# DLRM tower: all picked ids spread ahead of the first pick, the second table unit loaded ahead of the dense features

**Profile.** The page is one execution under the profiler, slowest core; times in us unless marked ns, Lnnn a source line. Parts: engine busy times, 40 slices in busy tenths (PEclk is TensorE's granted clock), DMA queues, the critical chain, the costliest instruction groups (busy, mean ns, idle before and its releaser), DMA issues.

```text
span 124.9 us, 2147 instructions
## 1 busy us (share of the span) xinstructions
PE 107.3 (86%) x726; PEld 93.9 (75%) x726; DVE 66.0 (53%) x206; ACT 81.5 (65%) x232; POOL 74.5 (60%) x81
## 2 busy tenths in 40 slices
PE   5999659799999998893899995899986399898693
PEld 5698347588888887793899993799984299897591
DVE  1493389999969930698033675042583005693011
ACT  4534498789798935999634779944789627684020
POOL 2787878978787777777777777777777300001000
PEclk9999976999999999999999999999999999999999
DMA  1899844168993121212221212221212200000000
GB/s 46 237 277 305 225 135 131 70 167 192 349 383 104 50 58 42 66 47 63 57 65 42 68 42 63 57 65 47 66 42 66 58 5 0 0 0 7 15 0 1
DMA packets 7417, 11.58 MB, mean 93 GB/s; under 512 B 2293, under 2 KB 3477, under 8 KB 7406
## 3 DMA queue, kind: packets, MB, share of 16 engines
q1 hardware_dynamic: 5070, 6.72, 18.2%
q0 software_dynamic: 2336, 4.73, 13.8%
HBM read 11.23 MB, written 0.00 MB: 90 GB/s over the span
## 4 chain that ended last, share of the span: by engine, by line
POOL 58%; issue 18%; PE 10%; DMA 5%; DVE 5%; SPq 1%; ACT 0%
POOL rows L238 58%; DVE gram L266 4%; PE ps L592 3%; PE ps_g L563 3%; PE ps_g L592 2%; DMA rows<-tbl,ids_sb 2%; PE ps_g L609 2%; DMA gram<-side 2%; DMA ids_sb<-ids 1%; SPq L183 1%; DVE side L268 1%; PE ps_t L541 0%; SPq L188 0%; PE ps L622 0%; DVE h L339 0%
## 5 line engine op out<-in xcount | busy, mean ns | idle before, releaser
L238 POOL DMA_INDIRECT rows<-tbl,ids_sb x72 | 73.1, 1015 | 23.2 <-issue 21.3
L266 DVE COPY gram<-ps_g 26x32 f32<-26x32 f32 x128 | 23.4, 182 | 37.6 <-PE ps_g L563 35.4
L563 PE MATMUL ps_g<-xt 128*122 128x108 f32 x256 | 30.0, 272 | 1.9 <-ACT side L268 0.6
L266 ACT COPY gram<-ps_g 26x32 f32<-26x32 f32 x128 | 22.7, 178 | 13.0 <-PE ps_g L563 11.2
L563 PEld LDWEIGHTS ps_g<-xt 128*122 128x122 f32 x256 | 28.4, 187 | 3.0 <-DVE side L268 1.6
L526 PE MATMUL ps_g<-masks,table_hi 125*128 125x512 f32 x56 | 23.4, 418 | 3.6 <-DVE masks L287 3.6
L528 PE MATMUL ps_g<-masks,table_lo 125*128 125x512 f32 x56 | 22.8, 407 | 0.0
L382 ACT COPY xt<-ps_t 128x512 f32<-128x512 f32 (+1 forms) x20 | 18.9, 985 | 3.9 <-PE ps_t L541 3.8
L287 DVE TENSOR_SCALAR masks<-pick_ids,row_no 125x1024 fp32r<-125x1024 f32 x28 | 19.7, 756 | 0.1
L526 PEld LDWEIGHTS ps_g<-masks,table_hi 125*128 125x128 f32 x56 | 11.1, 198 | 6.4 <-issue 4.2
L541 PE MATMUL ps_t<-ident,rows 128*128 128x128 f32 x72 | 11.2, 275 | 3.5 <-DMA rows<-tbl,ids_sb 1.8
(11 more groups left out here) (54 smaller groups left out, 84.8 us busy)
## 6 DMA issues: line engine op xcount, KB each, us to landing
table<-tbl SPq DMA_DIRECT2D x16, 224.0 KB
rows<-tbl,ids_sb POOLq DMA_INDIRECT x72, 2.6
w_sb<-w_pairs SPq DMA_DIRECT2D x1, 1024.0 KB, 8.6
h<-w_dense SPq DMA_DIRECT2D x1, 512.0 KB, 5.4
w_sb<-w SPq DMA_DIRECT2D x1, 512.0 KB, 8.9
table<-tbl SPq DMA_DIRECT2D x16, 26.0 KB
dense_sb<-dense SPq DMA_DIRECT2D x1, 256.0 KB, 4.1
gram<-side SPq DMA_DIRECT2D x12, 15.0 KB
```

The costliest lines, as they stand in the source:

```text
L238: pool.indirect_dma_start(out=rows[:, step % RING, f - a, :], out_offset=None, in_=tables[f], in_offset=bass.IndirectOffsetOnAxis(ap=ids_s ...
L266: copy(gram[Q * q:Q * q + NF - 1, t % 2, :, s0:s0 + PART].rearrange("p c (k s) -> p c k s", s=GB), block_j[0:NF - 1, G0 + q::NQ])
L563: last = pe.matmul(ps_g[0:MG, part % 2, i // GB, c:c + NQ * NF], xt[:, t, s].rearrange("p j f -> p (j f)")[:, 0:MG], xt[:, t, s, :, 0:NF], ...
```

**Timings so far.**

- time, median of 3 runs: 126.68 us (126.66 to 126.98)
- time of the profiled execution: 126.69 us
- its span: 124.9 us
- PE busy: 107.3 us (86%)
- ACT busy: 81.5 us (65%)
- POOL busy: 74.5 us (60%)
- DVE busy: 66.0 us (53%)
- chain that ended last: POOL 58%, issue 18%, PE 10%, DMA 5%, DVE 5%

**Task.**

```python
e = jnp.stack([tbl_f[ids[:, f]] for f in range(26)], axis=1)      # 512 x 26 x 128
combined = jnp.concatenate([dense[:, None, :], e], axis=1)        # 512 x 27 x 128
inter = jnp.einsum('bfd,bgd->bfg', combined, combined)
iu0, iu1 = np.triu_indices(27, k=1)
h = jnp.concatenate([dense, inter[:, iu0, iu1], dense], axis=1)   # 512 x 607
h = jnp.maximum(h @ W_top1 + b_top1, 0.0)                         # 512
h = jnp.maximum(h @ W_top2 + b_top2, 0.0)                         # 256
y = h @ W_top3
```

**Modification.** Ids 6 and 7 are spread right after id 5, ahead of the first pick, and the five warming matmuls before the dense transposes are gone. Table unit 1 is issued ahead of the dense features. The dense transposes come after the second pick (`u == 1`), and ScalarE's copies of them after its `hi(2)`, with `hi(1)` after the first `last_mask`. VectorE sets the pads of `xt` and `gram` after the masks of unit 3 rather than of unit 1.

```diff
             load_unit(0)
+            load_unit(1)
             sp.dma_start(dense_sb[:], dense.rearrange("(t p) d -> p t d", p=P)).then_inc(dense_in, 16)
-            for u in range(1, UNITS):
+            for u in range(2, UNITS):
                 load_unit(u)
...
                 for c in range(first, end):
                     mask(k, c)
-                if u == 1:
+                if u == 3:
                     dve.memset(xt[:].rearrange("p t s j f -> p (t s j) f")[:, :, NF:Q], 0.0)
                     dve.memset(gram[:], 1.0).then_inc(pads_ready, 1)
...
             hi(0)
-            hi(1)
             keep_ids(4)
             keep_ids(6)
             act.wait_ge(row_no_ready, 2)
             last_mask(0)
-
-            act.wait_ge(transposed, 1)
-            act.copy(dense_t[:], ps_t[:, 0])
-            for t in range(TILES):
-                last = act.copy(xt[:, t, :, :, 0].rearrange("p s j -> p j s"),
-                                ps_t[:, 0, t].rearrange("p (j s) -> p j s", j=NQ))
-            last.then_inc(xt_ready, 1)
+            hi(1)
             for u in range(UNITS):
                 if u + 2 < UNITS:
                     hi(u + 2)
+                if u == 0:
+                    act.wait_ge(transposed, 1)
+                    act.copy(dense_t[:], ps_t[:, 0])
+                    for t in range(TILES):
+                        last = act.copy(xt[:, t, :, :, 0].rearrange("p s j -> p j s"),
+                                        ps_t[:, 0, t].rearrange("p (j s) -> p j s", j=NQ))
+                    last.then_inc(xt_ready, 1)
...
             spread_ids(5)
-            for i in range(WARM_AGAIN):
-                pe.matmul(ps_g[:, 0, 0, 0:P], ident[:], ident[:], start=True, stop=True)
-            pe.wait_ge(dense_in, 16)
-            for t in range(TILES):
-                last = pe.transpose(ps_t[:, 0, t], dense_sb[:, t], ident[:])
-            last.then_inc(transposed, 1)
+            pe.wait_ge(pick_ids_act, 3)
+            spread_ids(6)
+            spread_ids(7)
...
                 if u == 0:
                     pick_first()
-                    pe.wait_ge(pick_ids_act, 3)
-                    spread_ids(6)
-                    spread_ids(7)
                 else:
                     pick(u)
+                if u == 1:
+                    pe.wait_ge(dense_in, 16)
+                    for t in range(TILES):
+                        last = pe.transpose(ps_t[:, 0, t], dense_sb[:, t], ident[:])
+                    last.then_inc(transposed, 1)
                 if u in TURN_AFTER:
```

More of the change, by code:

```diff
@@ L24 @@
 WARM = 4
-WARM_AGAIN = 5
 def pair_layout(nf):
```

**Estimate beforehand.** The prediction took GpSimd's row of 72 gathers to set the end. It summed 126.7 - 0.3 (gathers) + 1.7 (clock) = 128.1 us and predicted 128.0 us, range 125.5 to 129.3.

**Effect.** The edit cost 2.3% of the run time.

| | before | after |
|---|---|---|
| time, median | 126.68 us (126.66 to 126.98) | 129.92 us (128.83 to 130.09) |
| ratio, 95% interval | | 1.0232 (1.0173 to 1.0291) |
| span of the profiled execution | 124.9 us | 128.1 us |
| start of the last gather | 97.03 us | 98.50 us |
| start of the last transposes | 99.69 us | 101.07 us |

The change makes the kernel slower by 2.3%, 3.2 us. In the two profiled executions this splits without a rest at the last transposes: they come 1.4 us later, and the work behind them takes 1.8 us longer.

What follows compares the result with a forecast made beforehand.

Steps and rivals of the forecast that it cites:

- The gathers set the end: GpSimd's 72 gathers: the last begins at 97.0 us, TensorE waits 1.84 us for it, and the remaining 25.2 us depend on it.
- The gathers gain 0.3 us, give or take 1: GpSimd's gathers stretch by 5.1 us, 1.8 in one under the gram memset and next subtraction; expected gain 0.3 us.
- TensorE begins the products 3 us earlier: First tile on TensorE: ids 6 and 7 spread early and memsets moved start products about 3 us earlier, without moving the gathers.
- The wait at the fifth pick: TensorE at the fifth pick: a wait on the memsets gives back some of its gain; no size given.
- The longer idling may put the clock down, for 1.7 us: Idling before the last two transpose groups starts the tail near 1.2 GHz, costing 1.7 us; a little likelier than not.

**Why the prediction was wrong.**

The forecast was 128.0 us with a range up to 129.3; the change took the kernel from 126.68 to 129.92 us. The direction was right and the size was not.

The main cause of the slowdown is TensorE's clock in the tail. The changed kernel waits 2.70 us and 1.31 us for gathered rows with one group of transposes in between, and within the first of these waits the granted clock falls to 0.50, the 1.2 GHz level; before, at the same place, the clock was 1.00. From the last transposes to the end it then takes 27.0 us instead of 25.2. With matmuls of no use placed in those two waits the clock stayed at 1.00, the tail took 25.1 us and the kernel 127.48 us instead of 129.92. The rest, a ratio of 1.0072 (1.0042 to 1.0102) to the kernel before or 0.8 to 0.9 us, is the gathers and, for 0.1 to 0.2 us, the extra matmuls themselves.

The low clock is not the changed kernel's alone. On the two chips where the experiments ran, the kernel before took 128.6 to 129.5 us in 10 of 23 executions, at a mean granted clock of 0.960 to 0.973. None of these was profiled, so that the clock fell at the same place is likely and not shown. What the change did is to make the fall regular: all nine executions with its waits unfilled (four of the changed kernel, four with the memsets put back, one with the subtractions cut) had a mean clock of 0.959 to 0.973, and the three profiled ones had the fall ahead of the last transposes. With the waits filled none of 16 took more than 128.01 us, on a chip where 7 of 16 executions of the kernel before took 128.6 us or more. So the 2.3% hold against executions of the kernel before that kept their clock; against the ten others, whose median is 128.98 us, the changed kernel is 0.9 us slower, which is about what the gathers cost.

- **The gathers set the end.** Right. The last gather began 1.47 us later and the last transposes 1.38 us later. With a GpSimd operation added to the kernel before, 0.71 us of delay at the last gather made 0.6 us at the end of the span (125.5 against 124.9 us).
- **The gathers gain 0.3 us, give or take 1.** This is the step that failed. In the profile they lost 1.4 us. I looked at the one gather that lay under the memset of `gram` and the next subtraction, and that one did not change (2.73 us before, 2.68 us after). What changed was how many others met a subtraction of 1.2 us, and where in it. In both profiles every gather of more than 1.1 us that began under a subtraction ended 0.80 to 0.83 us after it: four before, which lost 2.0 us together, and five after, which lost 3.2 us. The costliest is the gather of 1.95 us at 20.66 us, where the subtraction began 0.09 us ahead of it. In the kernel with the waits filled, whose code is the same up to there, the subtraction began at 20.72 us and the gather took 0.94 us. With the subtractions cut to one column the stretching of all gathers fell from 6.6 to 2.8 us, and the last began at 94.85 us. So the term is real and has a spread of about a microsecond between executions, from start times that differ by a tenth. The four executions of the changed kernel, 128.83 to 130.09 us, fit that. Part of the loss is not chance: with the waits filled, the kernel with the memsets at their new place took 127.48 us (six executions, none below 127.22) and the one with them back at their old place 126.92 us (ten, none above 127.11), and only 0.1 to 0.2 us of that may be the two extra matmuls that the first has more. The range of 1 us was too tight as well as centred on the wrong side.
- **TensorE begins the products 3 us earlier.** It was 1.1 us. The wait at the fifth pick, which the forecast named but did not price, is 2.46 us: VectorE's memset of `xt` (2.19 us) and of `gram` (0.91 us) now lie between TensorE and its masks. The clock behind that wait was 0.50 for 3.1 us, at a stage where matmuls lead. With the memsets back at their old place the products began about 2.4 us earlier than that. None of it reaches the end, since the gathers are waited for behind it.
- **The longer idling may put the clock down, for 1.7 us.** Right in kind: 1.8 us in the profile, and 2.4 us by the medians with and without the filled waits, a part of which is the gathers' chance. That the size came so near is partly luck. The forecast took half of a low stretch of 3.5 us that begins with the tail. The stretch lasted 6.8 us, from 98.4 to 105.2 us, and began in the wait ahead, so that 4.1 us of it fell into the tail. With the memsets put back a stretch of about the same length put 4.9 us into the tail and cost 2.3 us; with the subtractions cut it was 6.0 us and 2.7 us. I gave it little more than even odds. All four executions of the changed kernel had a mean granted clock of 0.960 to 0.973; the kernel before had 0.986 in its profile, from one low stretch near 17 us. The Trainium skill, "TensorE: Matmul & The Clock Gate", section "Part 1: The HAM clock gate", says that the array runs at half its rate after it has been idle and at the full rate again once it has been busy for a while. The trace agrees: 1.91 us for eight matmuls after the waits and 1.06 us for the same eight with the waits filled.

Summed by the two profiles: 126.7 + 1.4 (gathers) + 1.8 (clock) = 129.9 us, and the profiled execution took 130.06. The forecast had -0.3 in place of 1.4.

On the gathers the Trainium skill, "SBUF — State Buffer", section "Who interferes with whom", says that VectorE and GpSimd share a port pair as an exclusive lock, and that a VectorE instruction with two SBUF inputs contends with a GpSimd instruction that reads SBUF. These traces agree: the subtraction has two SBUF inputs, the gather reads its ids from SBUF, gathers that began under a subtraction took up to 1.95 us, and with the subtractions cut the longest of all 72 took 1.38 us. The section also infers that an instruction such as the subtraction leaves descriptor generation alone; whether a gather is held at its ids or at its descriptors, no run here separates.

The strongest rival for the gathers, the table loads that share the DMA engines, is out, as the loads were the same in the run without subtractions, and the long gathers end at a fixed distance from a subtraction. The place of the memsets alone is not the cause of the slowdown either: with them put back the last gather began at 96.54 us, earlier than before the change, and the kernel still took 128.38 us, since the clock was 0.50 at 99 us. With the memsets back and the waits filled it took 126.92 us, ratio 1.0015 (0.9996 to 1.0033): clock and gathers account for all of the loss, and TensorE's earlier start gained nothing. What stays open is how likely the fall of the clock is at given waits: the kernel before waits 1.84 us for the last group, and 13 of its 23 later executions took at most 127.21 us.

**What to carry to other kernels.**

Speed won on an engine that then waits for another is not free: on TensorE it becomes idling, and idling ahead of a tail that TensorE leads can cost more than the gain. Look at the last wait before the tail, add the lead to it, and ask whether the granted clock fell behind any wait of that length elsewhere in the same trace; a few matmuls of no use in the wait are a cheap remedy and a cheap test (10 and 7 of them cost 0.1 to 0.2 us here). Where GpSimd's gathers set the end, count which of them start under a wide VectorE operation, and treat the sum as uncertain by one such hit.

**What was not expected of the hardware.**

- A gather that begins just ahead of a subtraction is spared, and one that begins just behind it waits for its end: 0.94 us at 0.06 us ahead, 1.95 us at 0.09 us behind. The gather of 1.95 us ends 0.82 us after the subtraction (20.57 + 1.22 = 21.79, and 22.61).
- The memset of `gram` does not by itself stretch a gather. Followed by a full subtraction it cost 1.7 us (2.68 us); followed by one of a single column, a gather that began 0.12 us after the memset took 0.95 us.
- The low clock at an early stage (0.50 for 3.1 us near 31 us) left no trace at the end, while 4.1 us of it behind the last transposes cost 1.8 us.
- A gather can also be stretched without a subtraction: in the changed kernel one that began at 40.67 us, under a mask operation, took 1.30 us, while most others under masks took 1.02 us. No experiment shows why.
